# A routed FFN on one core: when ScalarE rounds expert 2's weights, how many idle products TensorE runs before the first tile, and where two sums of pairs stand

## What was changed

Between the copies of h, ScalarE no longer rounds pieces of expert 2 (three pieces, whose weights are waited for): they move behind the sigmoids, where nine pieces are rounded now instead of six. On TensorE, six idle products into bank 0 stand ahead of the products that give the row numbers; of the two groups of nine idle products ahead of the first tile, the second goes, and with it its wait for the stores of h. On VectorE, the sums of low pairs 3 and 4 stand ahead of the last yT_lo instead of behind it.

```diff
             def copy_and_store_h(b):
                 for j in range(b * JB, (b + 1) * JB):
                     copy_h(j)
-                    if b in (1, 2) and j < (b + 1) * JB - 1:
+                    if b == 1 and j < (b + 1) * JB - 1:
                         split_high(1)
                 act.wait_ge(s_hcopied, j + 1)
                 act.dma_start(by_token(h_rows[b * SEQ:(b + 1) * SEQ]),
                               h_sb[:, b * JB:(b + 1) * JB].unsqueeze(1)).then_inc(s_hstored, 16)
-                if b < BATCH - 1:
-                    split_high(2 if b == 1 else 1)
+                if b < 2:
+                    split_high(1)
...
             for s in range(TILES + 1):
+                if s == TILES:
+                    add_low(range(3, 5))
                 if live(s - 1):
                     yT_low(s - 1)
...
-            add_low(range(3, JT))
+            add_low(range(5, JT))
...
             pe.wait_ge(s_hcopied, 6)
+            for _ in range(6):
+                pe.matmul(bank[0][:], ones[:], ones[:, 0:1].to_broadcast([P, 512]), start=True, stop=True)
             pe.wait_ge(s_tileno, 1)
...
             pe.wait_ge(s_hcopied, JT)
-            warm(WARM)
-            pe.wait_ge(s_hstored, 16 * BATCH)
             warm(WARM)
```

## The computation

```python
def cond(x, W, A, Bm, scalings, adapter_idx):        # x: (4, 256, 256) f32
    h = einsum('btd,od->bto', x, W)
    xa = einsum('btd,brd->btr', x, A[adapter_idx])   # rank 16, one adapter per batch entry
    return h + einsum('btr,bor->bto', xa, Bm[adapter_idx]) * scalings[adapter_idx]

def ffn(h, gate_w, gate_b, w1, b1, w2, b2):          # h: 1024 tokens x 256, 8 experts
    top_vals, top_idx = top_k(h @ gate_w.T + gate_b, 2)
    routing = softmax(top_vals)
    for e in range(8):
        u = h @ w1[e].T + b1[e]                      # 512 columns
        y = u[:, 0::2] * sigmoid(1.702 * u[:, 0::2]) * (u[:, 1::2] + 1.0)
        out += (y @ w2[e].T + b2[e]) * sum(routing * (top_idx == e))
    return out

result = x + ffn(cond(x, ...), ...)                  # all float32
```

## The kernel as it stood

| what | value |
|---|---|
| median of 3 runs (lowest to highest) | 111.93 us (111.2 to 113.04) |
| profiled execution, its span | 111.33 us, 109.6 us |
| TensorE busy, share of the span | 93.0 us, 85% |
| VectorE, ScalarE, GpSimd busy | 68.4, 62.2, 53.3 us |
| chain that ended last | PE 61%, DMA 24%, SyncE's queue 5% |
| mean granted TensorE clock | 0.923 of full |

### Its profile

The page is one execution under the profiler, slowest core; times in us unless marked ns, Lnnn a source line. Parts: engine busy times, 40 slices in busy tenths (PEclk is TensorE's granted clock), DMA queues, the critical chain, the costliest instruction groups (busy, mean ns, idle before and its releaser), DMA issues.

```text
span 109.6 us, 2471 instructions
## 1 busy us (share of the span) xinstructions
PE 93.0 (85%) x665; PEld 81.4 (74%) x665; DVE 68.4 (62%) x210; ACT 62.2 (57%) x157; POOL 53.3 (49%) x71
## 2 busy tenths in 40 slices
PE   6899999529996899999999999999999999984000
PEld 2397889326434799988999999999999999972000
DVE  0265748898953998699857646635644444477940
ACT  3110763067992377865777776786777777842000
POOL 7600000000377752488777777777777774333300
PEclk9985999995579999999999999999999999999755
DMA  2989999995138788501366664334334431958790
GB/s 45 369 264 404 460 437 381 414 389 194 42 103 249 236 283 257 173 0 48 96 194 194 191 191 120 112 94 120 100 90 111 115 120 52 296 225 253 272 341 0
DMA packets 8395, 22.02 MB, mean 201 GB/s; under 512 B 1408, under 2 KB 1632, under 8 KB 8256
## 3 DMA queue, kind: packets, MB, share of 16 engines
q1 hardware_dynamic: 5296, 14.42, 37.2%
q0 software_dynamic: 2256, 6.16, 18.4%
q10 hardware_dynamic: 832, 1.29, 3.2%
HBM read 16.76 MB, written 5.11 MB: 200 GB/s over the span
## 4 chain that ended last, share of the span: by engine, by line
PE 61%; DMA 24%; SPq 5%; issue 2%; DVE 2%; ACT 2%; DVEq 0%; POOLq 0%
PE up_banks L805 28%; DMA w_raw<-in_w 16%; PE bank L805 14%; PE bank L712 5%; PE bank L798 4%; DMA big<-pair_rows 4%; PE bank L824 4%; DMA pair_rows<-rows,pair_idx 3%; SPq L268 2%; PE bank L777 2%; PE bank L705 1%; PE bank L847 1%; DVE base L657 1%; SPq L271 1%; PE bank L838 1%
## 5 line engine op out<-in xcount | busy, mean ns | idle before, releaser
L359 POOL DMA_INDIRECT rows<-h_rows,row_idx x23 | 22.2, 966 | 30.3 <-DMA h_rows<-big 23.6
L367 POOL DMA_INDIRECT pair_rows<-rows,pair_idx x23 | 22.9, 995 | 12.9 <-ACT rows L461 9.1
L805 PE MATMUL up_banks<-w_hi,hT_hi 128*128 x92 | 28.0, 304 | 0.0
L805 PE MATMUL up_banks<-w_lo,hT_hi 128*128 x92 | 25.9, 282 | 0.0
L805 PE MATMUL up_banks<-w_hi,hT_lo 128*128 x92 | 25.8, 281 | 0.0
L654 DVE TENSOR_TENSOR yT_lo<-bank,yT_hi 128x256 fp32r<-128x256 f32 x23 | 9.7, 421 | 14.0 <-ACT yT_hi L457 14.0
L805 PEld LDWEIGHTS up_banks<-w_hi,hT_hi 128*128 128x128 f32 x92 | 17.3, 188 | 0.4
L805 PEld LDWEIGHTS up_banks<-w_lo,hT_hi 128*128 128x128 f32 x92 | 17.4, 189 | 0.0
L805 PEld LDWEIGHTS up_banks<-w_hi,hT_lo 128*128 128x128 f32 x92 | 17.3, 188 | 0.0
L509 DVE TENSOR_TENSOR w_lo<-w_raw,w_hi 128x512 fp32r<-128x512 f32 x24 | 15.9, 707 | 0.6 <-ACT w_hi L400 0.6
L400 ACT CAST w_hi<-w_raw 128x512 fp32r<-128x512 f32 x18 | 10.5, 617 | 9.7 <-DMA w_raw<-in_w 8.5
(11 more groups left out here) (118 smaller groups left out, 149.0 us busy)
## 6 DMA issues: line engine op xcount, KB each, us to landing
w_raw<-in_w SPq DMA_DIRECT2D x5, 768.0 KB, 17.5
w_raw<-in_w SPq DMA_DIRECT2D x9, 256.0 KB, 3.7
b_all<-in_b SPq DMA_DIRECT2D x1, 2048.0 KB, 14.8
big<-in_xT SPq DMA_DIRECT2D x4, 256.0 KB, 7.7
h_rows<-big ACTq DMA_DIRECT2D x4, 256.0 KB, 4.9
base<-in_x SPq DMA_DIRECT2D x4, 256.0 KB, 2.9
big<-pair_rows SPq DMA_DIRECT2D x2, 512.0 KB, 4.2
big<-pair_rows SPq DMA_DIRECT2D x4, 256.0 KB, 3.8
```

The source lines that it names most:

```text
L359: pool.indirect_dma_start(rows[:, i], None, h_rows[:, :], bass.IndirectOffsetOnAxis(ap=row_idx[:, i:i + 1], axis=0)).then_inc(s_gather[i], 16)
L367: pool.indirect_dma_start(pairs[:, :], bass.IndirectOffsetOnAxis(ap=pair_idx[:, i:i + 1], axis=0), rows[:, i], None).then_inc(s_scatter[i ...
L805: last = pe.matmul(dst, lhsT[:, cut], which[:, bass.ds(weight + k * stride, I)], start=start and k == 0 and n == 0, stop=k == KH - 1 and n ...
```

## Measured

Change in run time: +0.8%.

The changed kernel took 113.33 us (median of 21 runs, 111.74 to 114.62); the kernel before, run beside it, 113.21 us (111.2 to 115.24). The ratio is 1.008 with a 95% interval of 1.0049 to 1.0111: 0.8% slower, inside 2%, and not the 1.6% gain that was forecast. The ratio compares the faster runs alone (those of each kernel within 1.5% of its own fastest); over all 21 runs of each the medians differ by 0.1%. The profiled execution took 113.33 us, its span is 111.4 us. A repeat of the same kernel in a later comparison gave 1.0023 (0.996 to 1.0086), so the size of the loss is uncertain, and by that repeat it can be nothing; that there is no gain of 1.6% is not.

The account below looks back on a forecast made before the run. The prediction took the first tile's start as the bound: TensorE's 18 idle products last, the first gather about 2 us ahead of their end. It summed 111.9 - 1.8 = 110.1 us and predicted 110.0 us, range 108.6 to 111.8.

Parts of the forecast that it names:

- h is stored well before 27.6: ScalarE's copies of h, freed of the wait for expert 2: first gather starts at most 1.4 us earlier, landing near 30.3.
- The nine idle products left ahead of tile 0 run at the half clock and end near 31.9.: TensorE before tile 0: clock 0.50 until about 31.2, about 0.43 us each, nine 3.8 us; a gain of 1.7 us.
- the case of an early end: TensorE's six new products hold full clock, nine end near 30; gather and VectorE's weight pieces then limit; gain 2.7 us at most.
- Tile 0 is turned (transposed, TensorE's first work on it) 1.7 us earlier.: Start of tile 0 on TensorE: idle products end near 31.9 instead of 33.62, a gain of 1.7 us.
- Tiles 0 to 22 follow each other on TensorE, so the gain reaches the end.: TensorE across all tiles: the gain at the start of tile 0 carries through to the kernel's end.
- The two sums give 0.1 us or nothing.: VectorE's tail: two sums (0.4 us each) move ahead, but the last four start at 103.54 after a DMA wait.
- The strongest way to the other side: TensorE's first two tiles at half clock: 12 up products twice as long, 3 us lost against 1.7 gained; 113.2 us.

## Looking back

### Why the prediction was wrong

The forecast was 110.0 us, 108.6 to 111.8; the changed kernel took 113.33 us against 113.21 for the kernel before (ratio 1.008, 1.0049 to 1.0111). Of the 3.3 us between forecast and time, 1.3 us are the kernel before itself, which the forecast took at 111.9 us from three runs; the rest is the gain that did not come.

**Main cause: the change moves tile 0 ahead on TensorE alone. The gathers start when they did (29.0 to 29.2 us), and with them the weight loads and roundings that later tiles need, so the head start does not reach the end.** Gate n is VectorE's gating of tile n. With the clock at full, a second execution of the changed kernel had gate 0 at 35.58 against 36.90 before, 1.32 us ahead, gate 5 at 51.26 against 51.06, 0.20 us behind, and gate 20 0.86 us behind. With the remaining group of nine idle products ahead of tile 0 taken out too, gate 0 came at 36.73 and gate 5 at 51.26 again. With the second idle group alone taken out of the kernel before, gate 0 was 1.67 us ahead, gate 5 0.86 us, and gate 20 0.16 us behind.

In the second execution the traces show where it went. In tile 1 ScalarE waited 0.97 us for expert 5's weights with yT_hi next in its order, and TensorE stood 1.00 us: of a lead of 1.33 us, 0.37 us was left at gate 2. These weights are loaded when the first gathers land. Between gates 4 and 5 VectorE's three pieces of w_lo took 2.83 us instead of 2.30, beside more of GpSimd's rounding. And the chain that ended last ran from the store of h through GpSimd's gathers (from 29.01), its rounding of experts 6 and 7 and the rows of tile 10, never through tile 0. With expert 5's weights loaded at the landing of the stores instead, TensorE's waits for yT_lo fell from 2.0 to 0.5 us in the trace, but the timed ratio stayed at 1.0016 (0.9964 to 1.0069). So that a wait for these weights takes most of the head start in tile 1 is shown; that the kernel gets faster without it is not.

One number stands against the whole account: the kernel with the second idle group alone taken out was timed at 0.9934 (0.9871 to 0.9997), so some of a head start may reach the end. Why nothing of it is left with the rest of the change stays open.

**The loss in the profiled execution is the half clock.** There the nine idle products ended at 30.44, TensorE stood 2.04 us, and the granted clock was 0.50 from 32.8 to 39.6. The up products of tiles 0 and 1 took 2.57 and 1.99 us instead of 1.53 and 1.46, and a lead of 0.70 us became a lag of 1.12 us at gate 1, which stayed until tile 20 (1.31 us). A second execution of the same kernel had no such fall. How often it comes, and how much of the 0.8% it makes, stays open: with the second idle group back, the ratio was 0.9973 (0.991 to 1.0035) without and 1.0103 (1.0053 to 1.0153) with the wait for the stores, both with the clock at full in the first tiles.

Step by step:

- *"h is stored well before 27.6", so the gather can start 1.4 us earlier at most.* Wrong. The last store was issued 4.2 us earlier and landed at 28.4 against 28.3 before: it took 6.47 us among the weight loads, against 2.1 us after them. The gather started at 29.16 (29.01 in the second trace) against 29.00. With only the rounding of expert 2 taken from between the copies, in the kernel before, it started at 29.01. This term was worth 0, and the first gather, which I had landing near 30.3, landed at 32.3 (31.9 in the second trace).
- *The nine idle products left ahead of tile 0 run at the half clock and end near 31.9.* They ended at 30.44, because the clock came back at 29.3 instead of 31.3, and near 31.5 in the second trace. I had given the case of an early end, but with a gather that landed at 30.3; with the true landing it leaves TensorE idle, which is the bad case.
- *Tile 0 is turned (transposed, TensorE's first work on it) 1.7 us earlier.* The turn came 1.0 us earlier in the first trace and 1.4 in the second: near the forecast, a little less because the gather holds it.
- *"Tiles 0 to 22 follow each other on TensorE, so the gain reaches the end."* Wrong, and the step that matters most. In the kernel before TensorE hardly waited, 0.8 us in all between 36 and 94 us, but that tells only that the loads were just in time for that start. With tile 0 1.3 us ahead it waited 2.0 us for yT_lo alone.
- *The two sums give 0.1 us or nothing.* Right: with them put back the ratio was 1.0024 against 1.0023 for the changed kernel beside it.
- *The strongest way to the other side: half clock in the first two tiles, 113.2 us.* That the measured 113.33 us lies beside it is chance, as the kernel before had moved by 1.3 us. The profile shows the mechanism, in part: it cost some 1.8 us (from 0.70 ahead to 1.12 behind), not 3, as the clock came back in the midst of tile 1. It was given too small a chance, because it was tied to the number of idle products and not to the stretch between their end and the landing.

### What to carry to other kernels

A stage with no waits in the profile may still have several feeders that are just in time; before a head start is counted to the end, follow each feeder back to what starts it, and count only what starts earlier too. Here a small store issued under queued bulk loads landed when they were nearly through, so price an earlier issue by a landing time measured under the same traffic. Between the idle products and tile 0, an idle stretch of 0.55 us in the second execution did not keep the clock from coming back (at 32.3 us), one of 2.04 us in the first was followed by its fall, and the same nine products ended at 30.4 or 31.5 us, as the clock came back early or late: count such products by the slowest and the fastest case.

### What the runs showed of the hardware

- A 256 KB store took 2.1 and 3.0 us (median 2.5) behind most of the weight loads. The last one of the changed kernel took 6.47 us: the DMA engines moved 397 to 436 GB/s from 21 to 25 us, under 170 from 26 us on, and it landed at 28.4. The stores of the changed kernel took between 6.5 and 9.1 us. The Trainium skill, "DMA: Bandwidth & Descriptors", section "Queues, rings and completion order", says that each DMA engine takes turns between the queues that it has work for. The traces agree in that the store on ScalarE's queue took longer while SyncE's loads moved.
- The first 15 us of TensorE differ from execution to execution of one kernel. The sixteen products that fold the adapters took 3.70 us in all, 5.39 us or 6.0 to 6.1 us, with nothing changed ahead of them; the row numbers came at 26.9 to 27.5 us in the first two cases and at 29.6 to 29.9 us in the third. In the second case the granted clock was 0.50 from 7.7 to 10.6 us and a product took up to 0.63 us, against 0.38 us at 1.00. In the third most of them took 0.63 us while the clock view said 1.00, so where it is in doubt the durations of equal products are the better witness. The kernel before took 111.2 to 115.2 us, a spread of the same size; that it comes from this is not shown. The Trainium skill, "TensorE: Matmul & The Clock Gate", Part 1, says that how many products a kernel runs at the lower clock varies from run to run; the traces agree, with up to 2.9 us by the row numbers.
- After TensorE stood for 2.04 us behind a row of nearly continuous products the clock fell to 0.50, at 32.8 us; after it stood 1.0 us between the turns of tiles 0 and 1 in the kernel before it did not.
- VectorE's three w_lo pieces behind gate 4 took 2.3 to 2.8 us in the ten traces where GpSimd was rounding weights for all or part of that time, and 1.9 us in the one where it had ended (the kernel with the weight loads taken off the gathers). The next three took 1.9 us in every trace.
